# Four tables of preparing steps instead of two, with the bf16 middle parts of a causal block three slots behind their subtractions

**Profile.** How to read it: one execution, slowest core, us unless ns; L and a number is a source line. 1 busy time by engine, 2 the same in 40 slices (tenths; PEclk the granted TensorE clock), 3 DMA queues, 4 the chain that set the end, 5 groups by cost and what they waited for, 6 DMA issues and landing times.

```text
span 1135.2 us, 19023 instructions
## 1 busy us (share of the span) xinstructions
PE 1078.4 (95%) x6198; PEld 546.6 (48%) x6198; DVE 880.7 (78%) x2481; ACT 760.1 (67%) x1566; POOL 309.2 (27%) x339
## 2 busy tenths in 40 slices
PE   8899999999999999999999999999999898988986
PEld 5333444544445445554445544454444455544544
DVE  4887787778868897787877888688876778877744
ACT  4477777667776677766777667766786565666562
POOL 3011111105122240323304152131504426262220
PEclk9899999999999999999999999999999998999999
DMA  9150503203214040411315022051311314022001
GB/s 265 37 121 16 131 20 97 53 29 94 65 50 119 20 126 25 121 47 39 112 38 131 20 82 87 20 131 39 103 47 55 97 37 127 24 85 66 20 20 38
DMA packets 79778, 80.97 MB, mean 71 GB/s; under 512 B 13088, under 2 KB 68672, under 8 KB 79680
## 3 DMA queue, kind: packets, MB, share of 16 engines
q1 hardware_dynamic: 79616, 79.73, 25.8%
q0 software_dynamic: 64, 0.03, 0.0%
HBM read 20.71 MB, written 8.39 MB: 26 GB/s over the span
## 4 chain that ended last, share of the span: by engine, by line
PE 63%; DVE 17%; ACT 6%; POOL 5%; issue 4%; SPq 3%; DMA 2%; POOLq 0%; DVEq 0%; ACTq 0%
PE ps_work L1324 14%; PE ps_out L1228 13%; PE ps_max L1179 12%; PE ps_key L1204 11%; PE ps_work L1369 8%; DVE neg_max L925 5%; PE ps_work L1289 3%; POOL scratch L749 3%; ACT probs L803 3%; DVE scratch L1086 2%; DVE scratch L1089 2%; DVE ps_max L921 2%; POOL k_part L769 2%; PE ps_work L1238 1%; SPq L543 1%
## 5 line engine op out<-in xcount | busy, mean ns | idle before, releaser
L803 ACT ACTIVATE probs<-ps_key 128x512 f32<-128x512 f32 (+3 forms) x1024 | 515.0, 520 | 291.6 <-PE ps_key L1204 285.3
L925 DVE TENSOR_REDUCE neg_max<-ps_max 128x1 bf16<-128x512 f32 x512 | 337.1, 685 | 85.6 <-PE ps_max L1179 83.9
L1179 PE MATMUL ps_max<-k_stack,q_stack 96*128 96x512 bf16 (+3 forms) x1024 | 348.3, 346 | 26.8 <-DVE neg_max L921 11.2
L1204 PE MATMUL ps_key<-q_stack,k_stack 97*128 97x512 bf16 (+3 forms) x1024 | 347.6, 343 | 13.0 <-ACT probs L803 7.7
L921 DVE CUSTOM_DVE_ANT_0 ps_max<-ps_max,mask_b 128x128 f32<-128x128 f32 (+3 forms) x512 | 247.2, 504 | 106.0 <-PE ps_max L1179 104.4
L1228 PE MATMUL ps_out<-probs,v_ones 128*32 128x512 f32 (+3 forms) x2048 | 233.6, 528 | 0.6 <-POOL probs L693 0.6
L1179 PEld LDWEIGHTS ps_max<-k_stack,q_stack 96*128 96x128 bf16 x1024 | 99.6, 97 | 273.8 <-DVE neg_max L925 99.2
L693 POOL TENSOR_SCALAR_AFFINE_SELECT probs<-probs 128x512 f32<-128x512 f32 x128 | 81.9, 640 | 391.7 <-ACT probs L803 390.9
L1204 PEld LDWEIGHTS ps_key<-q_stack,k_stack 97*128 97x128 bf16 x1024 | 100.7, 98 | 134.4 <-ACT probs L803 81.9
L1228 PEld LDWEIGHTS ps_out<-probs,v_ones 128*32 128x32 f32 x2048 | 40.4, 108 | 73.5 <-issue 65.1
L921 DVE DVE_READ_ACCUMULATOR2_ANT neg_max<- 128x1 bf16 x512 | 73.3, 143 | 0.0
(11 more groups left out here) (96 smaller groups left out, 1256.3 us busy)
## 6 DMA issues: line engine op xcount, KB each, us to landing
k_stack<-k_part SPq DMA_DIRECT2D x108, 128.0 KB, 3.9
q_stack<-q_part SPq DMA_DIRECT2D x108, 128.0 KB, 3.6
k_stack<-k_part SPq DMA_DIRECT2D x42, 256.0 KB
q_stack<-q_part SPq DMA_DIRECT2D x42, 256.0 KB
x_in<-in_x SPq DMA_DIRECT2D x8, 512.0 KB, 4.1
q_stack<-shift_rows SPq DMA_DIRECT2D x256, 1.0 KB, 1.7
x_again<-in_x SPq DMA_DIRECT2D x8, 512.0 KB, 4.0
spill<-x_plain SPq DMA_DIRECT2D x8, 512.0 KB, 2.9
```

The lines of the kernel that those rows point to most:

```text
L803: act.activation(probs[step % RING][:, j, q0:T], ps_key[slot % 2][:, 0:T - q0], ACT.Exp, scale=SCALE).then_inc(on["exp_done"], 1)
L925: dve.tensor_reduce(out=dst, in_=src, axis=AX_X, op=ALU.max, negate=True)\
L1179: pe.matmul(dst[:, 0:keys], q_stack[n % 2][0:SPLIT_ROWS, h, P * qt:P * qt + P], k_stack[n % 2][0:SPLIT_ROWS, h, 0:keys], start=True, stop= ...
L1204: pe.matmul(ps_key[slot % 2][:, 0:T - q0], k_stack[n % 2][0:STACK_ROWS, h, P * kb:P * kb + P], q_stack[n % 2][0:STACK_ROWS, h, q0:T], star ...
```

**Old kernel.**

| what | value |
| --- | --- |
| time, median of 3 runs | 1139.02 us (1135.89 to 1141.25) |
| the profiled execution, its own time | 1136.95 us |
| its span in the trace | 1135.2 us, 19023 instructions |
| PE busy | 1078.4 us (95%), 6198 matmuls |
| DVE busy | 880.7 us (78%) |
| ACT busy | 760.1 us (67%) |
| POOL busy | 309.2 us (27%) |
| mean granted clock of PE | 0.989 |
| PE's share of the chain that ended last | 63% (DVE 17%, ACT 6%, POOL 5%) |

**Computes.**

```python
x = x + attn_a(layernorm(x))   # 16 heads of 16, full softmax, biases
x = x + tree(layernorm(x))
x = x + attn_b(layernorm(x))   # 16 heads of 16, rotary q and k, causal softmax, no biases
x = x + tree(layernorm(x))

def tree(x):                                       # depth 8: 255 gates, 256 leaves
    gate = sigmoid((x @ Wq.T) @ routers.T)
    leaf = products of gate or 1 - gate along each path
    return (leaf @ leaf_values) @ Wout_w.T + Wout_b
```

**Change tried.** The table of a plain block is doubled, by whether the block beside it is plain or causal, and so is that of a causal block; `prepare_work` picks one of four. The entries that differ from before are these. In the plain table beside a plain block, `values` 1 and `middle_k` 1 come later. In both causal tables all eight `middle` and `low` entries come one or two slots later. Beside a plain block `heads_q` 0 comes two slots earlier and the second slot pair of `values` 1 starts one earlier. Beside a causal block `heads_q` 0's second part comes one slot earlier and the four `products_k` three slots earlier. In a causal block the first `leaves` entry of the block before comes at slot 41 instead of 44. The work itself is the same.

```diff
 FINISH_IN_CAUSAL = (
-    ("turn_block", 1, (31,), 32), ("gates", 0, (35, 37), 38), ("gates", 1, (38, 39), 40), ("leaves", 0, (), 44),
+    ("turn_block", 1, (31,), 32), ("gates", 0, (35, 37), 38), ("gates", 1, (38, 39), 40), ("leaves", 0, (), 41),
...
-PREPARE_PLAIN = (
+PREPARE_PLAIN_IN_PLAIN = (
...
-    ("heads_q", 0, (6, 7), 8), ("heads_q", 1, (10, 11), 12), ("values", 0, (26, 27), 28), ("values", 1, (43, 45), 46),
+    ("heads_q", 0, (6, 7), 8), ("heads_q", 1, (10, 11), 12), ("values", 0, (26, 27), 28), ("values", 1, (44, 46), 47),
-    ("rest_k", 1, (), 7), ("middle_k", 1, (), 8), ("low_k", 1, (), 9), ("high_q", 0, (), 8), ("rest_q", 0, (), 10),
+    ("rest_k", 1, (), 7), ("middle_k", 1, (), 10), ("low_k", 1, (), 9), ("high_q", 0, (), 8), ("rest_q", 0, (), 10),
...
+PREPARE_PLAIN_IN_CAUSAL = (
...
-PREPARE_CAUSAL = (
+PREPARE_CAUSAL_IN_PLAIN = (
...
-    ("heads_q", 0, (6, 8), 8), ("heads_q", 1, (10, 11), 12), ("values", 0, (26, 27), 28), ("values", 1, (43, 45), 46),
+    ("heads_q", 0, (4, 6), 6), ("heads_q", 1, (10, 11), 12), ("values", 0, (26, 27), 28), ("values", 1, (42, 45), 46),
     ("products_k", 0, (), 4), ("products_k", 1, (), 4), ("products_k", 2, (), 7), ("products_k", 3, (), 7),
     ("rotate_k", 0, (), 10), ("rotate_k", 1, (), 11), ("high_k", 0, (), 11), ("high_k", 1, (), 12),
     ("products_q", 0, (), 12), ("products_q", 1, (), 12), ("products_q", 2, (), 14), ("products_q", 3, (), 14),
-    ("rest_k", 0, (), 12), ("rest_k", 1, (), 13), ("middle_k", 0, (), 13), ("middle_k", 1, (), 14),
-    ("low_k", 0, (), 16), ("low_k", 1, (), 16), ("rotate_q", 0, (), 18), ("rotate_q", 1, (), 19),
+    ("rest_k", 0, (), 12), ("rest_k", 1, (), 13), ("middle_k", 0, (), 15), ("middle_k", 1, (), 16),
+    ("low_k", 0, (), 17), ("low_k", 1, (), 18), ("rotate_q", 0, (), 18), ("rotate_q", 1, (), 19),
     ("high_q", 0, (), 19), ("high_q", 1, (), 20), ("rest_q", 0, (), 20), ("rest_q", 1, (), 21),
-    ("middle_q", 0, (), 21), ("middle_q", 1, (), 22), ("low_q", 0, (), 22), ("low_q", 1, (), 23),
+    ("middle_q", 0, (), 23), ("middle_q", 1, (), 24), ("low_q", 0, (), 24), ("low_q", 1, (), 25),
 )
+PREPARE_CAUSAL_IN_CAUSAL = (
...
+    ("heads_q", 0, (6, 7), 8), ("heads_q", 1, (10, 11), 12), ("values", 0, (26, 27), 28), ("values", 1, (43, 45), 46),
+    ("products_k", 0, (), 1), ("products_k", 1, (), 1), ("products_k", 2, (), 4), ("products_k", 3, (), 4),
...
+    ("rest_k", 0, (), 12), ("rest_k", 1, (), 13), ("middle_k", 0, (), 15), ("middle_k", 1, (), 16),
+    ("low_k", 0, (), 17), ("low_k", 1, (), 18), ("rotate_q", 0, (), 18), ("rotate_q", 1, (), 19),
...
+    ("middle_q", 0, (), 23), ("middle_q", 1, (), 24), ("low_q", 0, (), 24), ("low_q", 1, (), 25),
+)
...
-    for step, i, slots, slot in PREPARE_CAUSAL if causal(m) else PREPARE_PLAIN:
+    if causal(m):
+        table = PREPARE_CAUSAL_IN_CAUSAL if causal(m - 1) else PREPARE_CAUSAL_IN_PLAIN
+    else:
+        table = PREPARE_PLAIN_IN_CAUSAL if causal(m - 1) else PREPARE_PLAIN_IN_PLAIN
+    for step, i, slots, slot in table:
```

More of the change, by code:

```diff
@@ L88 @@
 )
-PREPARE_PLAIN = (
+PREPARE_PLAIN_IN_PLAIN = (
+    ("moments", 0, (), 34 - SLOTS), ("moments", 1, (), 38 - SLOTS), ("spread", 0, (), 39 - SLOTS),
+    ("normalize", 0, (), 43 - SLOTS), ("normalize", 1, (), 45 - SLOTS), ("normalize", 2, (), 47 - SLOTS),
+    ("normalize", 3, (), 49 - SLOTS), ("turn_normed", 0, (50 - SLOTS,), 51 - SLOTS),
+    ("turn_normed", 1, (54 - SLOTS,), 55 - SLOTS), ("heads_k", 0, (1, 2), 3), ("heads_k", 1, (3, 5), 6),
+    ("heads_q", 0, (6, 7), 8), ("heads_q", 1, (10, 11), 12), ("values", 0, (26, 27), 28), ("values", 1, (44, 46), 47),
+    ("high_k", 0, (), 3), ("rest_k", 0, (), 4), ("middle_k", 0, (), 5), ("low_k", 0, (), 7), ("high_k", 1, (), 7),
+    ("rest_k", 1, (), 7), ("middle_k", 1, (), 10), ("low_k", 1, (), 9), ("high_q", 0, (), 8), ("rest_q", 0, (), 10),
+    ("middle_q", 0, (), 11), ("low_q", 0, (), 12), ("high_q", 1, (), 12), ("rest_q", 1, (), 14),
+    ("middle_q", 1, (), 17), ("low_q", 1, (), 15),
+)
+PREPARE_PLAIN_IN_CAUSAL = (
     ("moments", 0, (), 34 - SLOTS), ("moments", 1, (), 38 - SLOTS), ("spread", 0, (), 39 - SLOTS),
@@ L108 @@
     ("products_q", 0, (), 12), ("products_q", 1, (), 12), ("products_q", 2, (), 14), ("products_q", 3, (), 14),
-    ("rest_k", 0, (), 12), ("rest_k", 1, (), 13), ("middle_k", 0, (), 13), ("middle_k", 1, (), 14),
-    ("low_k", 0, (), 16), ("low_k", 1, (), 16), ("rotate_q", 0, (), 18), ("rotate_q", 1, (), 19),
+    ("rest_k", 0, (), 12), ("rest_k", 1, (), 13), ("middle_k", 0, (), 15), ("middle_k", 1, (), 16),
+    ("low_k", 0, (), 17), ("low_k", 1, (), 18), ("rotate_q", 0, (), 18), ("rotate_q", 1, (), 19),
     ("high_q", 0, (), 19), ("high_q", 1, (), 20), ("rest_q", 0, (), 20), ("rest_q", 1, (), 21),
-    ("middle_q", 0, (), 21), ("middle_q", 1, (), 22), ("low_q", 0, (), 22), ("low_q", 1, (), 23),
+    ("middle_q", 0, (), 23), ("middle_q", 1, (), 24), ("low_q", 0, (), 24), ("low_q", 1, (), 25),
+)
+PREPARE_CAUSAL_IN_CAUSAL = (
+    ("moments", 0, (), 37 - SLOTS), ("moments", 1, (), 38 - SLOTS), ("spread", 0, (), 39 - SLOTS),
+    ("normalize", 0, (), 43 - SLOTS), ("normalize", 1, (), 45 - SLOTS), ("normalize", 2, (), 47 - SLOTS),
+    ("normalize", 3, (), 49 - SLOTS), ("turn_normed", 0, (50 - SLOTS,), 51 - SLOTS),
+    ("turn_normed", 1, (54 - SLOTS,), 55 - SLOTS), ("heads_k", 0, (1, 2), 3), ("heads_k", 1, (3, 5), 6),
+    ("heads_q", 0, (6, 7), 8), ("heads_q", 1, (10, 11), 12), ("values", 0, (26, 27), 28), ("values", 1, (43, 45), 46),
+    ("products_k", 0, (), 1), ("products_k", 1, (), 1), ("products_k", 2, (), 4), ("products_k", 3, (), 4),
+    ("rotate_k", 0, (), 10), ("rotate_k", 1, (), 11), ("high_k", 0, (), 11), ("high_k", 1, (), 12),
+    ("products_q", 0, (), 12), ("products_q", 1, (), 12), ("products_q", 2, (), 14), ("products_q", 3, (), 14),
+    ("rest_k", 0, (), 12), ("rest_k", 1, (), 13), ("middle_k", 0, (), 15), ("middle_k", 1, (), 16),
+    ("low_k", 0, (), 17), ("low_k", 1, (), 18), ("rotate_q", 0, (), 18), ("rotate_q", 1, (), 19),
+    ("high_q", 0, (), 19), ("high_q", 1, (), 20), ("rest_q", 0, (), 20), ("rest_q", 1, (), 21),
+    ("middle_q", 0, (), 23), ("middle_q", 1, (), 24), ("low_q", 0, (), 24), ("low_q", 1, (), 25),
 )
```

**Outcome.** Change in run time: -0.39%.

The changed kernel takes 1133.76 us, the median of 20 runs, against 1138.85 us of 20 runs of the kernel before. The ratio is 0.9961 with a 95% interval of 0.9944 to 0.9978, so by the ratio the change wins 4.4 us (2.5 to 6.4); the medians themselves differ by 5.1 us. The forecast was 1137 us.

The account below looks back on a forecast made before the run. The prediction took TensorE to bound the kernel, so only its idle time could be won: 3.6 + 1.5 - 3 = 2.1 us, from 1139.0 to about 1137 us, 8 in 10 between 1131 and 1142 us.

Parts of the forecast that it names:

- Five pairs beside plain blocks: Causal blocks prepared beside plain ones: at most 1.8 us each open on TensorE, 0.3 us each won, 1.5 us.
- Three late pairs: Causal beside causal: a third of 10.9 us waits won, 3.6 us; stack of q 1 us later each, 3 us lost.
- Leaves and plain table: The earlier leaves entries and the changed table of plain blocks: taken as nothing.
- The slower way: All eight causal blocks: q parts land 2.2 us later, TensorE stands, no gain; 17.6 us, 1156 us; over 0.5% slower 0.11.

**Why the prediction held in its range and missed the main reason.**

The change moves table entries so that ScalarE's middle parts of a causal block come two slots later. It was forecast to win 2.1 us, and won 4.4 us; the time, 1133.8 us, lies inside the forecast range of 1131 to 1142 us, and within 0.5% was called the likeliest outcome. A range of 11 us around so small a change says little about the mechanism, and the mechanism was in the main another one than forecast.

**The main cause.** In the kernel before, GpSimd subtracted the first low part of q at the moment when VectorE made its second subtraction of q, and that VectorE instruction took 1.48 us instead of the 0.67 us of the same instruction alone. The row maxima behind it came 0.8 us late, and TensorE, for which the kernel keeps only three banks (buffers in PSUM, the memory that TensorE writes) for the scores whose maxima are taken, lost 0.66 us of it. A later middle part makes the low part later, and the overlap is gone. It was shown apart from the order of ScalarE: with all slots as before and only GpSimd told to wait for VectorE, the five plain blocks in which a causal one is prepared were 3.00 us shorter in sum, and with `middle_q` and `low_q` moved alone 3.29 us. Read at slot 45, before the scatter of the block ends, both win 3.3 us and agree in each block to 0.02 us, so ScalarE's order adds nothing to the q half. With the parts of k moved too the five blocks were 4.17 us shorter, with the whole new table for these blocks 4.88 us, and in the changed kernel 4.74 us. The runs with GpSimd's wait and with the q half alone were single ones and took 1144.8 and 1140.1 us; 46 and 36 us of them were at half clock against 25.5 us in the trace of before, so the cause is shown in the lengths of the blocks, not in whole times. Without this table, all the rest of the change measured a ratio of 0.9999 to the kernel before (0.9978 to 1.0019).

The length of the slow subtraction also tells how the two engines met. GpSimd's instruction ran from 414.60 to 415.75 us; VectorE's was begun at 414.83 and ended at 416.31 us, 0.56 us behind GpSimd's end. As it takes 0.67 us alone, it did at most 0.1 us of its work before that, if the two ends are to be trusted so closely (times on GpSimd are rough). The row-maximum instructions of VectorE, which read PSUM, took 0.68 us beside GpSimd's low parts of k as well as without them. The Trainium skill, on the page "SBUF — State Buffer", in "Who interferes with whom", says that a VectorE instruction with two SBUF inputs contends with a GpSimd instruction that reads SBUF, because its second input comes through the read interface that the two share, and it calls such a contention an exclusive lock. The trace agrees, with 1.48 against 0.67 us for the subtraction and an unchanged 0.68 us for the row maximum.

**Five pairs beside plain blocks, forecast 1.5 us.** This is the term that failed. It capped the gain at TensorE's idle 1.8 us in a stretch of 70 us, rightly, and then took 0.3 us per pair, for which it gave no reason, where 0.95 us was measured (4.74 / 5) in the mean. It looked for the gain in exponentials that waited behind ScalarE's stalls, and took VectorE's lateness for a wait for GpSimd's products "which the change does not speed up". That VectorE's own instruction was stretched stood in the trace of before, in the 1.48 us beside 0.68 us for one and the same shape, and was not read. In the late pairs too, the stall of 1.51 us before ScalarE's second middle copy of q stood in front of a subtraction of 1.59 us, which takes 0.67 us after the change.

**ScalarE's order.** It does have a part. With `middle_k` later, ScalarE's copies for the output projection go ahead of it, and in block 5 the projection on TensorE begins 20.35 instead of 20.68 us into the block. Read at slot 45, both halves win 0.8 us more than the q half alone over five blocks (4.1 - 3.3), and the rest of the table, the earlier head projection and values, 1.0 us more (5.1 - 4.1). By the whole lengths of the blocks these are 0.9 and 0.7 us; single plain blocks differ by up to 0.4 us there from run to run, so those are rough.

**Three late pairs, forecast 3.6 us won and 3 us lost.** The balance was about right, its reason was not. These are blocks 12 to 14. Taken from those traces that have them at the full clock, block 12 takes 65.58 us with the new slots against 66.18 us, block 13 64.47 against 65.07 us and block 14 65.06 against 64.35 us: 0.5 us won in sum. In blocks 12 and 14 the changed kernel is 1.1 us ahead of the kernel before by slot 25; how much of this is the shorter subtraction and how much ScalarE's order was not shown. Then TensorE comes to the stack of q before its DMA: it waited 2.26, 2.03 and 2.12 us, 6.4 us in all, where it had waited 2.9 us. These waits lie 39 to 40 us into a block, at slot 36, where the first scores of the next block are made. At slot 36 the lead is 0.3 us in block 12 and nothing in block 14. The forecast said that the last part of q would come 1 us later and so land 1 us later. It is done 2.7 us later (32.9 instead of 30.2 us into block 14) and lands no later: SyncE issues the stacks' DMAs back to back, twelve for k in 10.4 us, six for q in 3.9 us, the shift rows in 2.5 us and the last six in 4.1 us, and begins the last six 31.70 us into block 14 before and 31.54 us after. TensorE waits longer because it arrives 1.0 us sooner. With the q parts of these pairs back at their old slots the queue began them at 31.55 us, and the kernel took 1132.0 us, not to be told from the changed kernel's 1133.8 us.

**Leaves and plain table, forecast nothing.** In the four causal blocks 4, 6, 8 and 10, which have the earlier leaves, this held: they take 249.76 us in sum against 249.68 us. It did not hold in block 14. In all three traces with the earlier leaves 0.8 us is lost there between slots 44 and 50, and TensorE waits 0.96 us for a row maximum where it waited 0.35 us. The leaves are the only entries of those slots that the change moves; no run put them back alone.

**The slower way,** all eight causal blocks held up by late parts of q for 17.6 us, did not come: beside plain blocks the changed kernel shows no wait for that DMA at all.

What stays open: why single plain blocks come out up to 0.4 us longer or shorter, a difference that arises at slots 49 and 50. It was not tried.

**What to carry to other kernels.**

Before moving a wait about, compare the durations of one instruction form inside the trace: a VectorE subtraction of 1.48 us beside the same shape at 0.67 us is time that no wait list names, and here it was the largest part of what a reordering won. The changed kernel still has such pairs: in the same five plain blocks the two subtractions of k take about 1.46 and 1.17 us beside GpSimd's products of q. No run tried to part these. If the slow one overlaps a GpSimd instruction with SBUF inputs, keep the two apart in time, by order or by one semaphore wait on the engine that is off the critical path. And before time is won ahead of a transfer, look at the queue that issues it: in the late pairs SyncE's queue was full from 14.4 to 35.6 us of the block, and of the 1.1 us that the reordering had won, the wait for the stack of q took back 0.8 us in block 12 and all in block 14.

**What the runs showed of the hardware.**

The granted clock decides more of a single run than this change does. The 20 runs of the changed kernel range from 1129.28 us, at a mean granted clock of 0.997, to 1143.81 us at 0.979, 14.5 us apart where the change is worth 4.4 us. One fall to the lower level can be watched in the profiled run of the changed kernel: it comes at 1023.4 us, within TensorE's wait of 2.12 us that ends at 1023.96 us (columns as in the stretches above; 0.57 is mostly 1.2 GHz):

```profile
1010.00:1023.00 13.00, 10.77 (x72) 5.53 (x72) 10.58 (x44) 7.34 (x17) 5.70 (x7) 1.00 0.48 141
1023.00:1031.00 8.00, 7.04 (x28) 4.59 (x29) 2.24 (x9) 3.17 (x7) 0.00 (x0) 0.57 0.02 4
```

Up to 1023 us TensorE was busy for 10.77 of 13 us, and block 14, in which this lies, takes 67.89 us against 64.35 us in the trace of before, which had no such stretch in that block; 0.8 us of the difference is the loss beside the earlier leaves. The waits of 2.26 and 2.03 us in blocks 12 and 13 were followed by none, so not every wait has this price. The Trainium skill, on the page "TensorE: Matmul & The Clock Gate", in "Part 1: The HAM clock gate (the "warmup" mystery)", says that a gate sets the clock by how busy the engine has lately been; the trace agrees in that this fall comes in idle time. In the middle of the kernel, blocks 3 to 11, where TensorE is busy for 68 to 69 of 70 us, no trace of this study shows the lower level, and there the kernels could be compared to tenths of a microsecond while whole runs could not.
